# Products of zeros in TensorE's waits, and last-row terms of an inverse Fourier chunk in pairs

### What does this kernel compute?

```python
# x: 16 x 32 x 96 x 96, float32
x = x + dynamic_conv(group_norm(x))
x = x + fourier_layer(group_norm(x))

def dynamic_conv(x, ...):
    gate = softmax(x.mean(axis=(-2, -1)) @ gate_w.T + gate_b)      # 7 experts
    kw1 = einsum('be,eoihw->boihw', gate, experts_w1) + conv1_w   # 3x3, per image
    kb1 = gate @ experts_b1 + conv1_b
    ...                                                            # kw2, kb2 in the same way
    return x + conv(relu(conv(x, kw1, kb1)), kw2, kb2)

def fourier_layer(x, wr, wi):
    X = einsum('bcnm,in,jm->bcij', x, Px_f, Pt_f)                  # 33 x 33 modes kept
    out_kept = einsum('bcij,coij->boij', X, wr + 1j * wi)
    return real(einsum('boij,in,jm->bonm', out_kept, Px_i, Pt_i))
```

### What does the change do?

- 24 products of zeros (`warm_early`) run on TensorE before the statistics and 12 behind them; `warm` products of constants are added between the first convolutions (3, 2 and 5), behind the first `columns` (6) and ahead of the inverse (7, moved there from ahead of `bank_products`).
- The copies of the last row are made twice, to rows 0 to 7 and 32 to 39 of `last`. The 8 last-row terms of chunk k + 1 are issued in turn with those of chunk k, on the other group of rows of the array; even chunks carry both.
- `last_row_products` stands ahead of the last three banks' products, and so do its copies on ScalarE and VectorE, ahead of the last select.
- The small inputs are loaded third and the weights of the first convolution ahead of the other constants; the tables are loaded behind the first corners. The store of image 0 between the two halves comes later, and its reload last.
- Orders on ScalarE, VectorE and TensorE are adapted.

```diff
--- before.py
+++ after.py
@@ -139,9 +139,10 @@
         n_room = norm[:].rearrange("p g m -> p (g m)")
         n_d = C * LP
         dsel = n_room[:, 0:n_d].rearrange("p (o l) -> p o l", o=C)
-        last = wx[0:QB].rearrange("p v b k n -> p (v b k n)")[:, 0:n_d].rearrange("p (o l) -> p o l", o=C)
+        last = wx[0:LP + QB].rearrange("p v b k n -> p (v b k n)")[:, 0:n_d].rearrange("p (o l) -> p o l", o=C)
 
         u_room = u[:].rearrange("p v i j q -> p (v i j q)")
+        warm_room = t_hl[:, 0, 0:512]
         z = g_room[:, 0:2 * OP * S * W].bitcast(F32).rearrange("p (o n) -> p o n", o=OP)
         results = o_room[0:H, 0:S * C * W].rearrange("n (s x) -> n s x", s=S)
         SLOT = (1, 0)
@@ -218,6 +219,7 @@
 
         st2_rhs, st2_sum, nrm2_done = sem("st2_rhs"), sem("st2_sum"), sem("nrm2_done")
         xn_scalar, xn_vector, xn_pool = sem("xn_scalar"), sem("xn_vector"), sem("xn_pool")
+        warm_ready = sem("warm_ready")
         t_ps, th_done, tl_done = sem("t_ps"), sem("th_done"), sem("tl_done")
         y_ps, yh_done, yl_done = sem("y_ps"), sem("yh_done"), sem("yl_done")
         p_ps, ph_done, pl_done = sem("p_ps"), sem("ph_done"), sem("pl_done")
@@ -328,14 +330,14 @@
 
             load_x(0)
             load_consts(0)
-            load_consts(1)
-            load_tables()
-            load_weights(1)
             load_small()
             load_weights(0)
+            load_consts(1)
+            load_weights(1)
             load_x(1)
             load_corners(0, 8)
             load_corners(8, 9)
+            load_tables()
             copy_ob(0, 0)
             copy_ob(1, 0)
             load_corners(9, 10)
@@ -350,13 +352,13 @@
             copy_ob(1, 1)
             copy_ob(2, 1)
             copy_ob(3, 1)
-            store_x2(0)
             load_corners(14, 16)
-            reload_x2(0)
             load_corners(16, 17)
             load_corners(17, 18)
+            store_x2(0)
             store_x2(1)
             reload_x2(1)
+            reload_x2(0)
             store_out(sp, 0, 2)
             store_out(sp, 2, 4)
             store_out(sp, 4, 5)
@@ -561,7 +563,8 @@
                 for t in (0, 1):
                     n = len(range(t, K1, 4))
                     ps = last_ps[C * t:C * t + QB, 0:C * n].rearrange("p (l o) -> p o l", l=n)
-                    ins = nc.scalar.copy(last[:, :, t:K1:4], ps)
+                    nc.scalar.copy(last[0:QB, :, t:K1:4], ps)
+                    ins = nc.scalar.copy(last[LP:LP + QB, :, t:K1:4], ps)
                 ins.then_inc(last_scalar, 1)
 
             def d_start(a):
@@ -587,27 +590,27 @@
             act.wait_ge(zeroed, CLEARED)
             nc.scalar.activation(unread[:], stat[:, 0:1], ACT.Exp)
             weight_squares()
+            g_high(0, 0)
             gate_exps(0)
             normalise(0, 0)
-            g_high(0, 0)
+            g_high(0, 1)
             normalise(0, 1)
-            g_high(0, 1)
+            normalise(0, 2)
             g_high(0, 2)
-            normalise(0, 2)
             g_high(0, 3)
+            normalise(0, 3)
             residual(0, 0)
-            normalise(0, 3)
             relu(0, 0)
             relu(1, 0)
             relu(2, 0)
             relu(3, 0)
+            relu(4, 0)
+            gate_exps(1)
+            normalise(1, 0)
+            g_high(1, 0)
+            g_high(1, 1)
+            normalise(1, 1)
             residual(0, 1)
-            relu(4, 0)
-            normalise(1, 0)
-            gate_exps(1)
-            g_high(1, 0)
-            normalise(1, 1)
-            g_high(1, 1)
             residual(1, 0)
             residual(1, 1)
             relu(0, 1)
...
@@ -651,16 +654,16 @@
             d_start(1)
             d_start(2)
             d_start(3)
+            last_row()
             d_start(4)
-            last_row()
             z_copy(0)
             z_copy(1)
             z_copy(2)
             z_copy(3)
             z_copy(4)
-            z_copy(5)
             final_copy(3)
             final_copy(4)
+            z_copy(5)
             z_copy(6)
             final_copy(5)
             z_copy(7)
@@ -863,7 +866,8 @@
-                    ins = nc.vector.tensor_copy(last[:, :, t:K1:4], ps)
+                    nc.vector.tensor_copy(last[0:QB, :, t:K1:4], ps)
+                    ins = nc.vector.tensor_copy(last[LP:LP + QB, :, t:K1:4], ps)
@@ -888,6 +892,7 @@
+            nc.vector.memset(warm_room, 0.0).then_inc(warm_ready, 1)
...
@@ -999,6 +1004,11 @@
 
                 for _ in range(n):
                     nc.tensor.matmul(ps[:], cst[:, 0:P // 2].bitcast(F16), cst[:, 0:256].bitcast(F16), start=True, stop=True)
+
+            def warm_early(n, ps):
+
+                for _ in range(n):
+                    nc.tensor.matmul(ps[:], warm_room[:, 0:P], warm_room, start=True, stop=True)
 
             def conv(k, s, part, ng, ps, left, right, lo, hi, kernel, signal):
                 a = CG * k
@@ -1179,14 +1189,22 @@
                     pe.wait_ge(last_vector, 1)
                 if k >= 3:
                     pe.wait_ge(z_done, k - 2)
-                terms = [(dsel, first_t), (last, last_t[0:QB])]
-                for n, (waves, rhs) in enumerate(terms):
-                    for o in range(2):
-                        for q in range(2):
-                            for l in range(2):
-                                at = 64 * q + LP * l
-                                ins = nc.tensor.matmul(zr_ps[k % 3][at:at + LP, S * W * o:S * W * (o + 1)], waves[:, 4 * k + 2 * o + q], rhs[:, l],
-                                                       start=(n == 0 and o == 0), stop=(n == len(terms) - 1 and o == 1))
+                tiles = [(o, q, l) for o in range(2) for q in range(2) for l in range(2)]
+
+                def product(m, o, q, l, waves, rhs, **edge):
+                    at = 64 * q + LP * l
+                    return nc.tensor.matmul(zr_ps[m % 3][at:at + LP, S * W * o:S * W * (o + 1)], waves[:, 4 * m + 2 * o + q], rhs[:, l], **edge)
+
+                for o, q, l in tiles:
+                    ins = product(k, o, q, l, dsel, first_t, start=(k % 2 == 0 and o == 0), stop=(k % 2 == 1 and o == 1))
+                if k % 2 == 0:
+                    if k > 0:
+                        pe.wait_ge(z_done, k - 1)
+                    for o, q, l in tiles:
+                        for m in (k, k + 1):
+                            at = slice(LP * (m - k), LP * (m - k) + QB)
+                            last_one = product(m, o, q, l, last[at], last_t[at], start=(m > k and o == 0), stop=(m == k and o == 1))
+                            ins = last_one if m == k else ins
                 ins.then_inc(i1_ps, 1)
 
             def columns_back(k):
@@ -1204,61 +1222,67 @@
                     nc.tensor.matmul(zc_ps[(2 * k + q) % 5][0:H, 0:4 * W], second_t[rows], z[rows, 2 * k:2 * k + 2].rearrange("p o n -> p (o n)"),
                                      start=True, stop=True).then_inc(i2_ps, 1)
 
+            pe.wait_ge(warm_ready, 1)
+            warm_early(24, bank[4])
             pe.wait_ge(const_ld[0], 16)
             pe.wait_ge(zeroed, CLEARED)
             stats(0)
+            warm_early(12, bank[4])
             pe.wait_ge(const_ld[1], 16)
             pe.wait_ge(small_ld, 16)
-            warm(4, bank[4])
             logits(0)
             weight_sums()
+            warm(4, bank[4])
             warm(3, bank[4])
+            kernels(0, 0)
             warm(2, bank[4])
             kernels(1, 0)
-            kernels(0, 0)
             conv1(0, 0, 0)
             conv1(0, 0, 1)
+            warm(3, bank[5])
             conv1(1, 0, 0)
             conv1(1, 0, 1)
             conv1(2, 0, 0)
+            warm(2, bank[5])
             conv1(2, 0, 1)
             conv1(3, 0, 0)
             conv1(3, 0, 1)
+            stats(1)
             conv1(4, 0, 0)
-            stats(1)
             conv1(4, 0, 1)
+            warm(5, bank[5])
             conv2(0, 0, 0)
             logits(1)
+            conv2(0, 0, 1)
             conv2(1, 0, 0)
-            conv2(0, 0, 1)
+            kernels(0, 1)
+            conv2(2, 0, 0)
             conv2(1, 0, 1)
...
@@ -1268,10 +1292,11 @@
             conv2(4, 1, 0)
             conv2(4, 1, 1)
             columns(2, 0, 0)
+            warm(6, bank[1])
+            stats2(1)
+            columns(1, 0, 0)
             columns(0, 0, 0)
-            stats2(1)
             columns(0, 0, 1)
-            columns(1, 0, 0)
             columns(1, 0, 1)
             columns(2, 0, 1)
             transposes(0, 1)
@@ -1299,21 +1324,22 @@
             bank_products(1, 0)
             bank_products(0, 1)
             bank_products(1, 1)
+            last_row_products()
             bank_products(2, 0)
             bank_products(3, 0)
             bank_products(2, 1)
             bank_products(3, 1)
             bank_products(4, 0)
             bank_products(4, 1)
-            last_row_products()
+            warm(7, zr_ps[2])
             rows_back(0)
```

(65 more changed lines are left out.)

### Where does the old version spend its time?

The page is one execution under the profiler, slowest core; times in us unless marked ns, Lnnn a source line. Parts: engine busy times, 40 slices in busy tenths (PEclk is TensorE's granted clock), DMA queues, the critical chain, the costliest instruction groups (busy, mean ns, idle before and its releaser), DMA issues.

```text
span 139.0 us, 3600 instructions; the slowest of 8 cores (130.2 to 139.0 us)
## 1 busy us (share of the span) xinstructions
PE 110.4 (79%) x1478; PEld 66.5 (48%) x1478; DVE 71.8 (52%) x190; ACT 65.0 (47%) x111; POOL 32.6 (23%) x46
## 2 busy tenths in 40 slices
PE   0002899898499999999999599978793999999930
PEld 0001635465254565556546589957692433334400
DVE  2363083998527487463278798577456020213140
ACT  4000793798959406898743176693222111113220
POOL 6001005178312400873453061000000000000720
PEclk9999999999757999999999658999999655559995
DMA  4999999993888789465499899947500000050486
GB/s 118 227 271 284 327 330 322 310 331 101 179 242 235 180 204 262 157 156 125 89 220 144 230 249 256 287 101 176 175 5 0 5 0 5 0 170 0 104 235 175
DMA packets 18081, 24.28 MB, mean 175 GB/s; under 512 B 7568, under 2 KB 14224, under 8 KB 18064
## 3 DMA queue, kind: packets, MB, share of 16 engines
q1 hardware_dynamic: 18064, 24.04, 64.1%
HBM read 15.76 MB, written 4.72 MB: 147 GB/s over the span
## 4 chain that ended last, share of the span: by engine, by line
PE 56%; DVE 9%; DMA 9%; issue 7%; POOL 5%; ACT 5%; SPq 4%; DVEq 1%; POOLq 0%
PE bank L1012 16%; PE bank L1188 13%; DMA wx<-in_weights 6%; PE bank L1204 6%; PE bank L1074 5%; PE bank L1090 4%; POOL xin L397 3%; PE bank L1156 3%; DVE u L857 3%; DMA o_room<-o_room 3%; POOL o_room L388 2%; DVE norm L876 2%; PE bank L1098 2%; PE bank L1001 2%; PE bank L1144 1%
## 5 line engine op out<-in xcount | busy, mean ns | idle before, releaser
L1012 PE MATMUL bank<-o_room,kern 128*64 128x480 f16 (+1 forms) x90 | 21.5, 395 | 1.9 <-DMA o_room<-o_room 1.9
L1013 PE MATMUL bank<-o_room,kern 128*64 128x480 f16 (+1 forms) x90 | 21.5, 395 | 0.0
L1012 PE MATMUL bank<-g_room,kern 128*64 128x480 f16 x90 | 19.4, 368 | 0.8 <-DVE kern L786 0.8
L1013 PE MATMUL bank<-g_room,kern 128*64 128x480 f16 (+1 forms) x90 | 18.7, 360 | 0.0
L888 DVE TENSOR_TENSOR o_room<-bank,o_room 96x384 f32<-96x384 f32 x12 | 6.3, 550 | 21.7 <-PE bank L1204 21.6
L388 POOL TENSOR_TENSOR o_room<-o_room 128x480 f16<-128x480 f32 (+3 forms) x16 | 12.2, 762 | 16.5 <-ACT o_room L508 15.7
L1012 PEld LDWEIGHTS bank<-o_room,kern 128*64 128x64 f16 x90 | 10.1, 119 | 11.1 <-issue 5.9
L429 POOL TENSOR_TENSOR o_room<-t_hl,o_room 96x384 f32<-96x384 f32 x4 | 3.9, 992 | 44.7 <-ACT t_hl L584 44.7
L577 ACT COPY g_room<-bank 128x384 f32<-128x384 f32 x8 | 3.8, 479 | 21.7 <-PE bank L1188 21.7
L1012 PEld LDWEIGHTS bank<-g_room,kern 128*64 128x64 f16 x90 | 9.4, 109 | 7.4 <-DVE kern L786 1.1
L506 ACT ACTIVATE o_room<-bank,kb,wsc 128x480 f32<-128x480 f32 (+2 forms) x12 | 7.9, 679 | 8.2 <-PE bank L1013 8.2
(11 more groups left out here) (123 smaller groups left out, 195.5 us busy)
## 6 DMA issues: line engine op xcount, KB each, us to landing
corn<-in_corners SPq DMA_DIRECT2D x16, 544.0 KB, 10.8
xin<-in_x SPq DMA_DIRECT2D x6, 384.0 KB, 8.5
x_scratch<-xin SPq DMA_DIRECT2D x8, 288.0 KB, 6.3
o_room<-x_scratch SPq DMA_DIRECT2D x16, 144.0 KB, 4.9
g_room<-g_room SPq DMA_DIRECT2D x4, 294.0 KB, 4.3
out<-o_room SPq DMA_DIRECT2D x2, 576.0 KB, 4.2
out<-o_room SPq DMA_DIRECT2D x4, 288.0 KB, 4.0
o_room<-o_room SPq DMA_DIRECT2D x8, 122.5 KB, 3.5
```

The lines of the kernel that those rows point to most:

```text
L1012: nc.tensor.matmul(ps[0:64, 0:ng[0] * W], left[:, wp, d, :], lo[:, gp, a:a + ng[0], d:d + W], **edge)
L1013: ins = nc.tensor.matmul(ps[64:128, 0:ng[1] * W], right[:, wp, d, :], hi[:, gp, a:a + ng[1], d:d + W], **edge)
```

### How fast was the old version?

| | before |
|---|---|
| time, median of 3 runs | 141.41 us (140.83 to 141.44) |
| time of the profiled execution | 140.79 us |
| its span, slowest core (6) | 139.0 us |
| spans of the 8 cores | 130.2, 138.3, 135.7, 138.3, 136.5, 137.8, 139.0, 137.9 us |
| mean granted clock of the 8 cores | 0.944, 0.870, 0.891, 0.865, 0.890, 0.865, 0.878, 0.877 |
| TensorE busy, core 6 | 110.4 us (79%) |
| VectorE, ScalarE, GpSimd busy | 71.8, 65.0, 32.6 us |
| chain of waits by engine | PE 56%, DVE 9%, DMA 9%, issue 7%, POOL 5%, ACT 5% |
| longest waits of TensorE | 10.7 us (2 times) for the statistics of the input, 2.7 us for the small inputs, 2.2 us for the last row, 1.9 us for a copy of a convolution's output |
| loads ahead of the weights | tables 273 KB and 432 KB, DMA at about 320 GB/s at 10 to 30 us |

### What did the forecast say?

The prediction took TensorE and its clock as the bound where the change acts. Its terms summed as 141.4 - 7.9 - 3.1 - 0.8 - 1.6 - 1.0 + 0.5 = 127.5 us, in a range of 122 to 134.5 us.

### Did it help?

Change in run time: -6.0%.

| | before | after |
|---|---|---|
| time, median | 141.43 us (140.83 to 143.28) | 132.81 us (132.23 to 134.64) |
| ratio to before | 1 | 0.940 (95% interval 0.929 to 0.950) |
| time of the profiled execution | 140.79 us | 133.25 us |
| span of the slowest core, range of the eight | 139.0 us, 130.2 to 139.0 | 131.5 us, 124.5 to 131.5 |
| mean granted clock of the cores | 0.865 to 0.944 | 0.924 to 0.960 |

The change is 6% faster. In some executions, whatever the kernel, some cores run at a lower clock; the ratios leave these out, so that the one for the last-row products apart rests on one execution of five and the one for filling and pairs on two of four.

A forecast was written before the change was run, and what follows sets the result against it.

The forecast's parts named there:

- Step 1: Inverse stage: filler products in the 2.2 us wait ahead keep TensorE at 2.4 GHz on every core, 7.9 us less.
- Step 2: Inverse, rows_back: two chunks side by side on different array rows let half the last-row terms vanish, 8 x 0.39 = 3.1 us.
- Step 3: Ahead of the inverse: the two copies of the last row leave the path into it, 0.8 us less.
- Step 4: Kernel start: first weight products in 2.9 us instead of 4.51, 1.6 us less; tables loaded behind the weights, perhaps 1 us.
- Step 5: Fillers at 37 to 43 us and near 77 us win 1 to 3 us, against one core still falling; net 0.5 us added.
- The way to a slower kernel: At 37 to 43 us and in the inverse: chip load causes the fall, fillers hasten it; about 143 us, slower 0.03.

### Why was the prediction right in direction and in range, and too low by 5.3 us?

The prediction was 127.5 us, in a range of 122 to 134.5 us, for a measured 132.81 us; before the change the kernel took 141.43 us. The range held with 1.7 us to spare, because it was 12.5 us wide: the prediction had two gains ahead of the inverse, and both came out as losses.

**Main cause of the measured outcome.** The kernel before ran 17 to 20.5 us of its inverse stage with TensorE at 1.2 GHz on seven of eight cores, behind a wait of 2.2 to 2.3 us for the copies of the last row; the one core that kept 2.4 GHz had waited 1.9 us. Seven products put into this wait keep the granted clock at 1.0. With them alone in the kernel before, the inverse went from 27.7 to 18.4 us on the median core and the time from 141.2 to 132.1 us. The whole change gives no more than that: 132.8 us.

**Step 1, the clock in the inverse: 7.9 us foretold, right in cause, a little small.** It compared core 6 (26.1 us) with core 0 (18.2 us), the only one that had kept its clock. Core 6 was a mild case; the median core had 27.7 us, so 9.3 us were to be had. The stretch at 0.50 was read too short as well: on core 6 it lasts from 108.5 to 125.5 us, not from 110 to 122 us, and 20.4 us on the median core. The Trainium skill, TensorE: Matmul & The Clock Gate, section What's actually happening, says that the throttled state is the default and that activity releases it. The trace agrees on the filling, 1.00 with it and 0.50 without; it differs behind a fall, where TensorE on core 2 of the kernel before was busy for 20.00 of 20.00 us from 103 to 123 us and stayed at 0.50. With the filling alone taken out of the changed kernel, the inverse went from 15.2 to 18.4 us and the time from 132.8 to 137.2 us.

**Step 2, pairs of last-row terms: 3.1 us foretold, 3.2 us measured.** With the products apart again the inverse took 18.4 us instead of 15.2 us, at the same clock. 32 records on two groups of rows take 0.88 us, 16 on one take 0.85 us.

**Step 3, the last row ahead of the last select: 0.8 us of gain foretold, 0.4 us of loss measured, and 0.7 us more ahead of it.** The prediction took the copies of the last row off the path, and overlooked that they are now twice as many and stand in ScalarE's order ahead of the copy from the last bank. On core 6 they run from 106.98 to 108.67 us, though the last-row products had ended at 102.50 us, and the inverse waits for what follows them. From the end of the last product that feeds the inverse (of the mixing or of the last row) to the inverse the median core took 2.28 us before and 2.66 us after; with filling and pairs alone in the kernel before, where the doubled copies come behind the last select, it took 3.09 us. So the earlier place gives back 0.4 us of the 0.8 us that the doubled copies cost. From the first mixing product to the inverse the median core took 11.1 us before and 12.2 us after. The other 0.7 us are gaps between the mixing products in which the trace shows nothing that TensorE waited for (0.86 and 0.73 us on core 2); their cause stays open.

**Step 4, the start: 2.6 us of gain foretold, 3 us of loss measured. This is the step that failed most.** The parts were as foretold and larger: the kernels' products took 3.0 instead of 4.5 us, and the first convolution began 4.9 us earlier. But what TensorE needed next, the first copy of the convolution's output, waited behind loads: with 2.9 MB of them asked for behind the copies, the second convolution began 4.3 us earlier. On core 6 of the kernel before it took 3.68 us from its issue at 33.39 us, and landed at 37.07 us; after the change it took 9.25 us from 28.74 us and landed at 37.99 us. The prediction didn't follow the gain up to the next transfer, though TensorE's wait of 1.9 us for this very copy stood among its numbers. A TensorE that arrives early only waits longer: 3.7 to 5.8 us on six cores, whose granted clock from 33 to 46 us has a mean of 0.61 to 0.74; the two cores that waited 1.3 and 2.1 us kept 1.00. With the start alone put back (no products of zeros, loads in the order of before) the waits are at most 1.9 us, the clock stays at 1.00 on all cores there, the inverse starts 3.9 us earlier and the kernel takes 129.6 us, a ratio of 0.919 to the kernel before against 0.940 for the change. Whether the products of zeros or the order of loads does it was not separated.

**Step 5, the other filling, set off against a core that falls: 0.5 us.** No core fell in the inverse. The 5 products behind the first convolution filled 1.25 us on core 6 and left the wait of 5.2 us for the copy behind them. Elsewhere the filling may have worked: from 33 to 46 us six cores of the kernel before also had 0.66 to 0.82, and with the added products and the start of before none falls; from 74 to 90 us the granted clock was 0.79 on seven cores before, and after the change 0.89 on six and 1.00 on two. No run has these products without the new orders around them, so what they are worth is not shown.

Sum: in the inverse 12.5 us were won, where 11.0 were foretold; its start came 4.4 us later, where 2.9 us earlier was foretold (0.8 + 1.6 + 1.0 - 0.5). That leaves 8.1 us on the profiled cores, and 8.6 us by the medians of the times.

**The way to a slower kernel** (the clock falls by the load of the chip, and filling makes it worse) is refuted for the inverse: with filling alone, all eight cores kept 1.0 in it.

**What stays open.** With only filling and pairs the kernel took 131.1 us (ratio 0.921 to 0.946), with all but the start 129.6 us (0.911 to 0.927). These overlap, so whether the other orders are worth anything can't be told. Moving 2.9 MB of loads behind the first copies brought the second convolution forward by 4.3 us and made the kernel no faster (134.9 us): TensorE then waited 2.5 to 6.0 us for the copies of the second image's input, and seven cores fell there, at 46 to 58 us.

### What carries over to other kernels?

Look for a short wait just ahead of a long TensorE stage, and compare the cores: where one has a granted clock of 1.0 and the others 0.5 in the same stage, the difference in its duration is what cheap products in that wait can give, provided they end before the wait does. Follow a gain at the start up to the next thing that TensorE waits for; if that is a transfer behind a full queue, the earlier start is a longer wait and can cost the clock. Copies added to an engine's order are on the path when they stand ahead of what the next stage waits for, even where their own data was ready long before.

### What did the runs show of the hardware that was not expected?

- TensorE stayed at 1.2 GHz for 17 to 20.5 us on seven cores of the kernel before while it was busy all the time: 16.00 of 16.00 us from 109 to 125 us on core 6 and 20.00 of 20.00 us from 103 to 123 us on core 2, both at a granted clock of 0.50. With the paired products and no filling it was 3.4 to 10.3 us.
- Core 6 of the kernel before fell behind a wait of 2.2 us, in a stretch (102.0 to 106.7 us) in which TensorE was busy for 2.50 of 4.70 us; with 1.69 us of the wait filled and 0.68 us left (core 7 of that kernel), no core fell. Core 0 of the kernel before didn't fall behind a wait of 1.9 us.
- The same copy took 3.68 us in the kernel before and 9.25 us after the change (core 6), asked for 4.65 us earlier, and landed at 37.07 and 37.99 us. With 2.9 MB of the loads ahead of it asked for behind the copies instead, it took 5.03 us (core 5).
